# Cross-attention with a mixture of experts: the values product with the probabilities as stationary operand

**Profile.** One profiled execution on the slowest core, in us unless ns is written; L12 is line 12 of the kernel. 1 busy time (PEld: TensorE's weight loads), 2 busy tenths in 40 slices (PEclk: granted clock), 3 DMA queues, 4 the chain that ended last, 5 costly groups with the idle time before them and its releaser, 6 DMA issues.

```text
span 195.0 us, 2376 instructions
## 1 busy us (share of the span) xinstructions
PE 161.0 (83%) x665; PEld 113.1 (58%) x665; DVE 171.4 (88%) x329; ACT 90.3 (46%) x162; POOL 94.4 (48%) x97
## 2 busy tenths in 40 slices
PE   4897279998698659989886899895899986989992
PEld 3553166586576436756654568563567663667662
DVE  4789877398987879999999999999999999999963
ACT  3269065667372544953532545523435543345410
POOL 7689990002623123125565744665653755653520
PEclk9999657999999999999999999999999999999999
DMA  5215995000000000000000000000000000000003
GB/s 146 76 27 146 270 339 161 3 0 2 0 0 2 3 0 0 2 0 0 3 0 0 0 0 0 3 0 0 0 0 0 0 0 0 2 0 2 0 3 108
DMA packets 8997, 6.33 MB, mean 32 GB/s; under 512 B 786, under 2 KB 7866, under 8 KB 8986
## 3 DMA queue, kind: packets, MB, share of 16 engines
q1 hardware_dynamic: 8498, 5.65, 9.7%
q0 software_dynamic: 112, 0.39, 1.1%
q10 hardware_dynamic: 376, 0.16, 0.3%
HBM read 5.28 MB, written 0.52 MB: 30 GB/s over the span
## 4 chain that ended last, share of the span: by engine, by line
DVE 52%; issue 21%; PE 19%; DMA 2%; POOL 1%; DVEq 1%; ACT 1%; POOLq 0%
DVE k_blk L850 14%; DVE k_blk L271 10%; DVE probs_mem L843 5%; PE bank L929 4%; PE bank L980 4%; DVE pick_now L679 4%; DVE xn L628 4%; DVE nmax L696 3%; DVE w_hi L860 2%; DMA x_sb<-in_x 2%; DVE sumT L712 2%; PE bank L1130 1%; PE bank L992 1%; PE bank L940 1%; DVE stats L620 1%
## 5 line engine op out<-in xcount | busy, mean ns | idle before, releaser
L576 ACT ACTIVATE probs_mem<-bank,b_now 128x512 f32<-128x512 f32 x64 | 43.6, 689 | 59.7 <-PE bank L1081 59.7
L271 DVE TENSOR_TENSOR k_blk<-probs_mem,k_blk 128x512 fp32r<-128x512 f32 x49 | 61.3, 1252 | 1.7
L1104 PE MATMUL bank<-k_blk,w_hi 128*128 128x512 f32 x128 | 43.9, 424 | 15.5 <-DVE k_blk L271 8.9
L1104 PEld LDWEIGHTS bank<-k_blk,w_hi 128*128 128x128 f32 x128 | 21.0, 188 | 30.8 <-DVE k_blk L271 15.5
L271 POOL TENSOR_TENSOR k_blk<-probs_mem,k_blk 128x512 fp32r<-128x512 f32 x15 | 20.9, 1396 | 33.9 <-DVE k_blk L850 33.9
L850 DVE CAST k_blk<-probs_mem 128x512 fp32r<-128x512 f32 x64 | 29.8, 477 | 0.0
L451 POOL TENSOR_TENSOR acc<-acc,probs_mem 128x512 f32<-128x512 f32 x15 | 21.5, 1431 | 15.5 <-DVE probs_mem L843 15.5
L1081 PE MATMUL bank<-x2T_hi,w_hi 128*128 128x512 f32 x64 | 25.8, 403 | 0.0
L395 POOL TENSOR_TENSOR w_lo<-w_sb,w_hi 128x512 fp32r<-128x512 f32 x16 | 22.6, 1411 | 6.6 <-DVE w_hi L860 6.2
L1081 PE MATMUL bank<-x2T_lo,w_hi 128*128 128x512 f32 x64 | 25.3, 396 | 0.0
L1104 PE MATMUL bank<-k_blk,w_lo 128*128 128x512 f32 x64 | 25.3, 396 | 0.0
(11 more groups left out here) (122 smaller groups left out, 229.4 us busy)
## 6 DMA issues: line engine op xcount, KB each, us to landing
w_sb<-in_L_ffn_W SPq DMA_DIRECT2D x16, 256.0 KB, 6.0
x_sb<-in_x SPq DMA_DIRECT2D x2, 256.0 KB, 4.2
out_y<-x_sb SPq DMA_DIRECT2D x2, 256.0 KB, 2.3
k_blk<-k_blk POOLq DMA_DIRECT2D x1, 384.0 KB, 4.1
ctx_sb<-in_ctx ACTq DMA_DIRECT2D x1, 128.0 KB, 3.9
wkv_sb<-in_L_xattn_Wkv SPq DMA_DIRECT2D x1, 128.0 KB, 3.9
wq_sb<-in_L_xattn_Wq SPq DMA_DIRECT2D x1, 64.0 KB, 3.5
bv_bc<-in_L_xattn_bkv SPq DMA_DIRECT2D x1, 64.0 KB, 3.5
```

The costliest lines, as they stand in the source:

```text
L271: return eng.tensor_tensor(hid_lo[:, jj % RING, :], hid[:, jj % RING, :], hid_hi[:, jj % RING, :].bitcast(F32), ALU.subtract)
L576: act.activation(hid[:, jj % RING, :], bank[jj % RING][:], ACT.Gelu_apprx_tanh, bias=bias).then_inc(gelu_done, 1)
L1104: ins = pe.matmul(bank[4 + jj // HC % 2][:], a[:, slot, 1, w], m[:, jj % RING, :], start=(hc == 0 and n == 0), stop=(hc == HC - 1 and n == 2))
```

**Starting point.**

| | before |
|---|---|
| median of 3 runs | 193.34 us |
| span of the profiled execution | 195.0 us |
| PE busy | 161.0 us, 83% |
| DVE busy | 171.4 us, 88% |
| ACT busy | 90.3 us, 46% |
| POOL busy | 94.4 us, 48% |
| reciprocal (L712) in the chain that ended last | 2% of the span |
| values product (L980) in that chain | 4% of the span |

**Reference program.**

```python
# x: 4 batches x 256 tokens x 128; ctx: 4 x 64 x 128; 16 heads of 8; 8 experts, 2 used, hidden 512
x = x + xattn(layernorm(x), ctx)
x = x + moe(layernorm(x))

def xattn(q, kv):
    Q = heads(q @ Wq + bq); K, V = heads(kv @ Wkv + bkv)
    attn = softmax(where(mask, -inf, Q @ K.T * 8 ** -0.5))   # 4 x 16 x 256 x 64
    return merge(attn @ V) @ Wo + bo

def moe(x):
    p = softmax(x @ Wg + bg); keep the 2 largest of 8, divided by their sum
    return sum_e p_e * (gelu(x @ W1[e] + b1[e]) @ W2[e] + b2[e])
```

**Change tried.** The probabilities become the stationary operand, 128 queries at a time, and `v_blk` the moving one: for each pair of heads 18 columns, 8 of values and one of ones for each head. The output has the queries on the partitions, and each head's sum stands in one column beside its 8 values. VectorE takes the reciprocal of 32 sums a partition and multiplies with it broadcast. The quotient is then transposed on TensorE (`turn_attn`) and copied to SBUF by ScalarE (`attnT_of`), where `sums_of` was. `v_blk` has a quarter of its former size, and fewer fills.

```diff
@@ -54,7 +54,7 @@
     HALF = P // 2
-    VS = P + 2 * HD
+    VW = HD + 1
     assert D == P and GH * HD == 32 and 2 * SK == P and TB == 2 and HT == 512 and KEYS == 256
@@ -103,7 +103,7 @@
         k_blk = sb("k_blk", [P, G, B, GH, SK], F32R)
-        v_blk = sb("v_blk", [P, B, PR * VS])
+        v_blk = sb("v_blk", [P, B, PR, 2, VW])
         stats = sb("stats", [P, T, 6])
@@ -116,7 +116,8 @@
         ext_sel = probs_mem[:, 0:GH * KEYS].rearrange("p (b j k) -> p b j k", b=B, j=GH)
-        sumT = sb("sumT", [P, S])
+        inv_sum = sb("inv_sum", [P, TB * HEADS])
+        attn = sb("attn", [P, TB, D])
         attnT = sb("attnT", [P, 2, S])
@@ -190,7 +191,8 @@
         st_done, exp_done = sem("st_done"), sem("exp_done")
-        pv_done, sums_ready, attn_ready = sem("pv_done"), sem("sums_ready"), sem("attn_ready")
+        pv_done, attn_ready = sem("pv_done"), sem("attn_ready")
+        attnT_done, attnT_ready = sem("attnT_done"), sem("attnT_ready")
         proj_done, x1_ready = sem("proj_done"), sem("x1_ready")
@@ -246,10 +248,7 @@
         Q_BANKS = ((0, 1, 4, 6), (5, 6, 5, 6))
-        v_diag = v_blk[:].rearrange("p b (r w) -> p b r w", r=PR)
-        V_FILLS = 5
-        PV = (slice(0, HALF), slice(HALF, P))
-        PS = (slice(HALF, P), slice(0, HALF))
+        V_FILLS = 2
@@ -371,17 +370,10 @@
             pool.wait_ge(fill_ready, 1)
-            pool.memset(v_blk[:, BH:B, :], 0.0).then_inc(v_filled, 1)
             pool.wait_ge(v_cleared, 1)
-            fills = 1
             for j in range(2):
-                rows = slice(SK * j, SK * (j + 1))
-                for r, at in ((0, HALF + HD * j), (PR // 2 - 1, VS - HALF + HD * j)):
-                    pool.wait_ge(v_filled, fills)
-                    pool.memset(v_diag[rows, :, r:r + PR // 2, at:at + HD], 1.0).then_inc(v_filled, 1)
-                    fills += 1
-            assert fills == V_FILLS
-            pool.wait_ge(v_filled, fills)
+                pool.memset(v_blk[SK * j:SK * (j + 1), :, :, j, HD:VW], 1.0).then_inc(v_filled, 1)
+                pool.wait_ge(v_filled, j + 1)
             pool.wait_ge(ld_bo, 16)
@@ -502,12 +494,9 @@
-            def sums_of(b):
-                act.wait_ge(pv_done, b + 1)
-                if b:
-                    act.wait_ge(attn_ready, 2 * b)
-                for gg in range(2):
-                    act.copy(sumT[PV[gg], :], bank[4 + b % 2][PS[gg], gg * S:(gg + 1) * S]).then_inc(sums_ready, 1)
+            def attnT_of(b):
+                act.wait_ge(attnT_done, b + 1)
+                act.copy(attnT[:, b % 2, :], bank[4 + b % 2][:, 0:S]).then_inc(attnT_ready, 1)
@@ -541,8 +530,12 @@
                 exps(b)
+                if b == B - 1:
+                    attnT_of(b - 1)
                 if b >= 2:
                     x2T_of(b - 2)
+                if 1 <= b < B - 1:
+                    attnT_of(b - 1)
                 if b == 0:
@@ -553,8 +546,8 @@
                     gate_exp(0)
-                sums_of(b)
             x2T_of(B - 2)
+            attnT_of(B - 1)
@@ -632,7 +625,7 @@
-            dve.memset(v_blk[:, 0:BH, :], 0.0).then_inc(v_cleared, 1)
+            dve.memset(v_blk[:], 0.0).then_inc(v_cleared, 1)
@@ -708,11 +701,12 @@
-                dve.wait_ge(sums_ready, 2 * (b + 1))
-                link(dve.reciprocal(sumT[:], sumT[:]))
-                for gg in range(2):
-                    dve.tensor_tensor(attnT[PV[gg], b % 2, :], bank[4 + b % 2][PV[gg], gg * S:(gg + 1) * S], sumT[PV[gg], :],
-                                      ALU.mult).then_inc(attn_ready, 1)
+                dve.wait_ge(pv_done, b + 1)
+                after(dve, attnT_done, b)
+                by_head = bank[4 + b % 2][:, 0:TB * HEADS * VW].rearrange("p (n w) -> p n w", w=VW)
+                link(dve.reciprocal(inv_sum[:].unsqueeze(2), by_head[:, :, HD:VW]))
+                dve.tensor_tensor(attn[:].rearrange("p t (h d) -> p (t h) d", d=HD), by_head[:, :, 0:HD],
+                                  inv_sum[:].unsqueeze(2).to_broadcast([P, TB * HEADS, HD]), ALU.mult).then_inc(attn_ready, 1)
@@ -785,7 +779,7 @@
                 cols = slice(HD * j, HD * (j + 1))
-                dve.tensor_tensor(v_diag[rows, :, :, cols],
+                dve.tensor_tensor(v_blk[rows, :, :, j, 0:HD],
                                   bank[5][rows, :].rearrange("p (b r w) -> p b r w", b=B, r=PR)[:, :, :, cols],
@@ -970,20 +964,28 @@
                     if b >= 2:
-                        pe.wait_ge(attn_ready, 2 * (b - 1))
+                        pe.wait_ge(attnT_ready, b - 1)
                     else:
                     pe.wait_ge(exp_done, PR // 2 * b + pair // 2 + 1)
-                    ins = pe.matmul(bank[4 + b % 2][:, gg * S:(gg + 1) * S], v_blk[:, b, pair * P:(pair + 1) * P],
-                                    probsT[:, b % 2, pair, :], start=(pair % 4 == 0), stop=(pair % 4 == 3))
+                    for t in range(TB):
+                        at = (t * PR + pair) * 2 * VW
+                        ins = pe.matmul(bank[4 + b % 2][:, at:at + 2 * VW], probsT[:, b % 2, pair, t * P:(t + 1) * P],
+                                        v_blk[:, b, pair, :, :].rearrange("p j w -> p (j w)"), start=True, stop=True)
                 if gg and PR // 2 - 1 in pairs:
+            def turn_attn(b):
+                pe.wait_ge(attn_ready, b + 1)
+                for t in range(TB):
+                    ins = pe.transpose(bank[4 + b % 2][:, t * P:(t + 1) * P], attn[:, t, :], ident[:])
+                ins.then_inc(attnT_done, 1)
+
             def project(b):
-                pe.wait_ge(attn_ready, 2 * (b + 1))
+                pe.wait_ge(attnT_ready, b + 1)
                 pe.wait_ge(ld_wo, 16)
@@ -1046,7 +1048,11 @@
                     turn_x2(b - 2)
+                if b == B - 1:
+                    turn_attn(b - 1)
                 values(b, 0)
+                if 1 <= b < B - 1:
+                    turn_attn(b - 1)
                 if b == B - 1:
@@ -1090,7 +1096,7 @@
                     if known(i) and i == 0 and jj == HC:
-                        pe.wait_ge(attn_ready, 2 * B)
+                        pe.wait_ge(attnT_ready, B)
                 if hc == HC - 1:
@@ -1120,8 +1126,9 @@
             up(0, 2)
+            turn_attn(B - 1)
+            up(0, 3)
             project(B - 1)
-            up(0, 3)
```

**Outcome.** The kernel now needs 3.7% more time.

The changed kernel takes 202.12 us (median of 4 runs), beside 193.95 us for the kernel before (median of 4): ratio 1.037, 95% interval 1.027 to 1.047. It is slower by 3.7%; I had forecast 194.9 us.

What follows compares the result with a forecast made beforehand. It took the attention part as bound by TensorE and VectorE handing work to each other, neither running free. The sum was 193.3 + 1.2 + 1.5 − 1.1 = 194.9 us, with a range of 191.5 to 197.8 us.

Steps and rivals of the forecast that it cites:

- The values product costs TensorE the same, at the pace of the gates.: Attention on TensorE: 32 records of 18 columns a batch, bound by weight loads, take some 3.6 us, against twice 1.97.
- Waits in the middle, transposes, and a gelu behind the copy and its table load: +1.2 and +1.5 us.: Attention: 3.0 us of TensorE waits and transposes less 1.8 us won, +1.2 us; first gelu's 1.28 us table load delayed, +1.5 us.
- The 1.8 us set against this as won: Ahead of the projections: 2.6 us of idle weight load over four batches, less about 0.2 us each, is saved.
- the whole forecast sum: Whole kernel: +1.2 us in attention, +1.5 us at the first gelu and −1.1 us from GpSimd's lost memset, on 193.3 us.
- My fastest way, 190.4 us: Whole kernel: waits in the middle vanish and the table load stays in idle time, 193.3 − 1.8 − 1.1 = 190.4 us.
- Lighter fills let the maxima parts start earlier: −1.1 us.: GpSimd loses a 2.02 us memset, so its bias sums end before VectorE's maxima parts, which sat behind them: −1.1 us.
- Hidden time can't be won.: Attention on VectorE: of about 1.9 us saved a batch, mostly beside the second values group, only the wait before the projection counts.

**Why the prediction was wrong.**

I forecast 194.9 us, within 2% of before, and the kernel took 202.12 us. The main cause is TensorE's clock. With the probabilities stationary and 18 columns moving, the granted clock fell to 0.66 of full on average between 40 and 80 us, where the kernel before had 1.00; the other matmuls there, those of the scores, projections and experts, were slowed as well (a pair of score records took 0.63 us instead of 0.40). With only the moving operand widened from 18 to 128 columns, at the same places in the bank, the changed kernel took 196.68 us instead of 205.06 us on one chip. With only the product's form put into the kernel before (probabilities stationary, 32 columns of ones moving, no transposes; its numbers are not the layer's) that one went from 194.62 to 200.75 us.

Point by point:

- "The values product costs TensorE the same, at the pace of the gates." This is the step that failed. At the full clock it holds: 16 records in 1.89 us, against 1.97 us for the 8 wide ones. (The small matmuls of the gates, with 0.51 us for four records, make 4.1 us of 32 records, not the 3.6 us that I wrote; two groups took 3.8 us, against 3.9 us before.) But the price was taken from rows at the full clock, and the change took that clock away, which no term of the sum allowed for: the second group of step 2 took 3.24 us, and the four records of the projection 1.20 us instead of 0.71. From the start of step 1 to the first `down` the kernel before took 32.3 us (70.96 − 38.65), the changed one 39.2 us (75.95 − 36.73), the one with 128 columns 33.3 us (70.60 − 37.29), and the one with 18 columns at the places of the 128 took 41.7 us (79.78 − 38.05). So of the 6.9 us that the change lost there about 5.9 are the narrow operand's, and at equal places its width made 8.4 us, as much as the two times differ. From the first `down` to the end the traces of both kernels and of all variants take 123.7 to 124.0 us.
- "Waits in the middle, transposes, and a gelu behind the copy and its table load: +1.2 and +1.5 us." The mechanism was there: with 128 columns, at the full clock, the waits were 0.18, 0.48 and 1.08 us and the transposes 0.44 us each, as forecast. The table load did follow the copy, and the first gelu came 0.9 us later (68.58 against 67.66 us), but VectorE, which splits its result for the first `down`, was done with the residual only at 69.30 us (69.78 before), so the `down` didn't suffer. The 1.8 us set against this as won was read too high. It came from the idle time of the weight loads ahead of the projections (2.6 us), but the matmuls themselves waited for VectorE's product only once, for 0.9 us (the row stands below). In the traces the stretch from step 1 to the first `down` grew by 1.0 us with 128 columns; by the times that kernel is 1.2% (2.3 us) over the kernel before, where the whole forecast sum came to +1.6 us. Whether the sum was too large or too small stays open. With the transposes placed later in TensorE's order the stretch shrank to 32.7 us and the kernel to 195.65 us. My fastest way, 190.4 us, dropped the 1.2 us of transposes together with the waits, though they would have stayed.
- "Lighter fills let the maxima parts start earlier: −1.1 us." Right. The second of them took 0.20 us instead of 1.19 and ended at 22.2 instead of 24.3 us, and the first scores of the transposed form started at 25.6 to 26.0 us in the five traces with the light fills, at 26.7 to 27.0 us in the three with the old ones.
- "Hidden time can't be won." Right: the reciprocal shrank by 1.40 us and VectorE's whole work by 10 us, and VectorE then waited 17.3 us for projections (2.6 us before), and 11.4 us even with 128 columns and a full clock.

The wait of TensorE's matmuls for the product in the kernel before, from 40 to 98 us (total us, times, longest):

```profile
PE bank L992 <- DVE attnT L714: 0.9, 1, 0.9
```

The Trainium skill, "TensorE: Matmul & The Clock Gate", Part 1, says that the gate's ratio follows how busy TensorE has been recently. By that rule read as busy time the clock should have held: ahead of the fall TensorE was busy 3.74 of the 4 us from 38 to 42 us; with 128 columns it was busy 3.82 of the same 4 us, and there the clock did not fall. Here the measurement decides. Nor does the share of weight loads tell the kernels apart: with 128 columns and the later transposes TensorE was busy 9.92 us and its weight load 9.37 us of the 10 from 50 to 60 us, at a clock of 1.00. What goes with the clock in these kernels is the width of the product's moving operand: from 40 to 60 us it was 1.00 with 256, 128 and 64 columns, and half in long stretches with 32 and 18. The same page of the Trainium skill, in its section on LDWEIGHTS, has the time of a weight load set by the columns of the stationary operand, which are 128 in all these products. At the full clock the trace agrees: 0.12 us a record with 18 moving columns (1.89 / 16) as with 128 (1.95 / 16). At the half clock a record took 0.22 us (3.58 / 16), so there the clock counts too.

What stays open: with 128 columns the kernel still times 1.2% over the kernel before, while the two profiled executions are about equal (spans of 194.4 and 195.0 us): that of before was timed at 196.2 us, beside a median of 194.6 us. Where its shorter executions gain was not seen. That the later transposes recover part of it (1.0121 to 1.0076) is likely, but the two intervals overlap. What brings the short falls of the clock behind 60 us with 128 and 64 columns was not isolated either.

**What to carry to other kernels.**

Ahead of swapping the operands of a matmul, ask not only what a record costs at the present clock but what the new form streams: here many short moving operands behind full weight loads halved the clock for everything that shares the stage, at a busy share of nearly 100%. Where the weight load sets the pace anyway, a wider moving operand costs little (1.95 us a group against 1.86), and surplus columns that are overwritten were worth 8.4 us here. And read the granted clock beside the busy time: the same 737 matmul records of the changed kernel were 170.6 us of busy time with 18 columns and 163.3 us with 128.

**What the runs showed of the hardware.**

- In the changed kernel the granted clock fell from full to half at 42.6 us, within the second group of 18-column matmuls of step 1 and with no idle time of TensorE in the microsecond ahead, and rose at 49.5 us, after the score matmuls with 256 moving columns (45.1 to 49 us), while TensorE was busy 0.50 of every 0.50 us at both levels.
- 16 records of a 128x128 weight load and a short matmul took 1.86 us with 18 columns, 1.87 with 32, 1.90 with 64 and 1.95 with 128, at the full clock; with 18 columns 3.24 us mostly and 3.58 us wholly at the half clock.
- Two kernels with the same 18 columns, placed differently in the bank, took 202.12 and 205.06 us (ratios 1.037 and 1.055 to before; the intervals meet at 1.047), with half-clock stretches of different lengths in their traces. A forecast for a kernel whose clock goes up and down needs a range for that.
